# The second FFN's first six chunks: every engine takes one chunk per rank, prepared one ahead

### Which function is being tuned?

```python
x = x + conv_attention(ctx, ctx, layernorm(x))            # L0
x = x + ffn_top2_of_8(layernorm(x))                       # first FFN
x = x + softmax_attention(layernorm(x), ctx)              # L1
xf = layernorm(x).reshape(1024, 256)                      # second FFN from here on
scores = sigmoid(xf @ gate_w.T)                           # 32 experts
idx = top6(scores, within the 4 best of 8 groups of 4)    # six experts for each token
w = 2.5 * chosen / sum(chosen)
for e in range(32):                                       # w11, w33: 128 x 256, w22: 256 x 128 for each expert
    act = silu(xf @ w11[e].T) * (xf @ w33[e].T)
    y += c[:, e] * (act @ w22[e].T)                       # c is w where e was chosen, else 0
x = x + y + shared_expert(xf)                             # f32 throughout
```

### What was edited?

In the second FFN only chunk 0 is prepared ahead of the first step. Steps 0 to 3 each prepare one chunk, s + 1; step 4 prepares chunks 5 and 6, and step 5 prepares chunk 7, from which point the distance is two again. TensorE does up(s), down(s - 1), turn(s + 1) in steps 1 to 3; in step 4 up(4), down(3), turn(5), down(4), turn(6); in step 5 up(5), turn(7). ScalarE does silu(s), take_y(s - 1), high_parts(s + 1) in steps 1 to 3, and in step 4 also take_y(4) and high_parts(6). In SyncE's step 3 the up weights of chunk 5 and the down weights of chunk 4 are asked for ahead of the wait for the last rows, and the rows of chunk 5 after it. The first FFN computes as it did; the branches are only written differently.

```diff
--- before.py
+++ after.py
@@ -320,13 +320,21 @@
 
 
             def ahead_of(r, prepare):
-                if n == 0 and r < 2:
-                    for t in range(2 * r):
-                        prepare(t)
-                else:
-                    prepare(r)
+                for t in range(2 * r) if r < 2 else (r,):
+                    prepare(t)
 
             return ahead_of
+
+
+
+        def by_rank(n, i, r):
+
+            return n == 1 and isinstance(i, int) and 4 * i + r < TOPK1
+
+        def prepares(i, r):
+
+
+            return ((1,), (1,), (1,), (1,), (1, 2), (2,))[4 * i + r]
 
         def is_zero(count):
 
@@ -544,7 +552,16 @@
                     here, later, region = held[0]
                     own, own_later = (upe == 1 and is_pre(n, s + t) for t in (0, 2))
                     down_src = None if own else of_unit(down_d, here, r % upe)
-                    if not (last and r >= 2):
+                    if n == 1 and first and r == 3:
+
+                        sp.wait_ge(f.w_split, 2)
+                        load(up_raw[1][:], of_unit(up_d, TOPK1 - 1, 0), f.up_in[1])
+                        sp.wait_ge(f.down_done, 1)
+                        load(down_raw[0][:], of_unit(down_d, TOPK1 - 2, 0), f.down_in[0])
+                        sp.wait_ge(f.x_split, 2)
+                        wait_sent(TOPK1 - 1)
+                        load(rowbuf[1][0:TILE[n], 0:TILES[n]], rows_of(TOPK1 - 1), f.rows_in[1])
+                    elif not (last and r >= 2):
                         c, first_unit, _, cslot, _ = chunk_of(n, i, r, 2)
                         slot, _ = step_slot(i, r, 2)
                         up_src, rows_src = None if own_later else of_unit(up_d, later, r % upe), rows_of(region)
@@ -563,7 +580,7 @@
                             load(rowbuf[cslot][0:TILE[n], 0:TILES[n]], rows_src, f.rows_in[cslot])
                         if not own_later and not (first and r < 2):
                             load(up_raw[slot][:], up_src, f.up_in[slot])
-                    if not first and not own:
+                    if not first and not own and not (n == 1 and isinstance(i, int) and s == TOPK1 - 2):
                         sp.wait_ge(f.down_done, s - 3)
                         load(down_raw[r][:], down_src, f.down_in[r])
 
@@ -860,7 +877,8 @@
                     last.then_inc(f.y_made, 1)
 
                 high_parts(0, 0, 0)
-                high_parts(0, 1, 0)
+                if n == 0:
+                    high_parts(0, 1, 0)
 
                 def step(i, r, first, last):
                     s = 4 * i + r
@@ -869,8 +887,16 @@
                     act.wait_ge(f.up_done, s + 1)
                     nc.scalar.activation(silu_g[r % 2][:, 0:CHUNK[n]], gate_up(n, r % 2)[0][:, 0:CHUNK[n]], ACT.Silu)\
                         .then_inc(f.silu_made, 1)
+                    if by_rank(n, i, r):
+                        if 0 < s < TOPK1 - 1:
+                            take_y(i, r, -1)
+                        high_parts(i, r, prepares(i, r)[0])
+                        if s == TOPK1 - 2:
+                            take_y(i, r, 0)
+                            high_parts(i, r, 2)
+                        return
                     if first:
-                        if r and not (n == 0 and r == 2):
+                        if r and r != 2:
                             take_y(i, r, -1)
                         ahead_of(r, lambda t: high_parts(i, t, 2))
                         return
@@ -1422,7 +1448,8 @@
                                             ALU.subtract).then_inc(f.w_split, 1)
 
                 low_parts(0, 0, 0)
-                low_parts(0, 1, 0)
+                if n == 0:
+                    low_parts(0, 1, 0)
 
                 def step(i, r, first, last):
                     s = 4 * i + r
@@ -1442,7 +1469,10 @@
                     else:
                         ins = nc.vector.tensor_tensor(out, sg, up_v, ALU.mult)
                     ins.then_inc(f.hid_made, 1)
-                    if first:
+                    if by_rank(n, i, r):
+                        for ahead in prepares(i, r):
+                            low_parts(i, r, ahead)
+                    elif first:
                         ahead_of(r, lambda t: low_parts(i, t, 2))
                     elif not (last and r >= 2):
                         low_parts(i, r, 2)
@@ -1821,19 +1851,27 @@
                     last.then_inc(f.down_done, 1)
 
                 turn_rows(0, 0, 0)
-                if upe == 1:
-                    turn_rows(0, 1, 0)
-
-                def turn_later(i, r):
-                    c, first_unit, _, _, _ = chunk_of(n, i, r, 2)
+
+                def turn_later(i, r, ahead=2):
+                    c, first_unit, _, _, _ = chunk_of(n, i, r, ahead)
                     back = (1, 2)[n]
                     if first_unit and not (isinstance(c, int) and c < back):
                         pe.wait_ge(f.x_split, c - back + 1)
-                    turn_rows(i, r, 2)
+                    turn_rows(i, r, ahead)
 
                 def step(i, r, first, last):
+                    if by_rank(n, i, r):
+                        s = 4 * i + r
+                        up(i, r, first)
+                        if 0 < s < TOPK1 - 1:
+                            down(i, r, -1)
+                        turn_later(i, r, prepares(i, r)[0])
+                        if s == TOPK1 - 2:
+                            down(i, r, 0)
+                            turn_later(i, r, 2)
+                        return
                     if first:
-                        if n == 0 and r == 2:
+                        if r == 2:
                             down(i, r, -1)
                             up(i, r, first)
                         else:
```

### Where does the old version spend its time?

How to read it: one execution, slowest core, us unless ns; L and a number is a source line. 1 busy time by engine, 2 the same in 40 slices (tenths; PEclk the granted TensorE clock), 3 DMA queues, 4 the chain that set the end, 5 groups by cost and what they waited for, 6 DMA issues and landing times.

```text
span 406.4 us, 5245 instructions
## 1 busy us (share of the span) xinstructions
PE 288.7 (71%) x1471; PEld 217.2 (53%) x1471; DVE 256.8 (63%) x758; ACT 167.9 (41%) x368; POOL 211.9 (52%) x238
## 2 busy tenths in 40 slices
PE   0899975610689999439899396583579999999600
PEld 0444433310679888126466174462559999999400
DVE  4499998570253443275886878788644576566366
ACT  1500003530255554525636534220265888878400
POOL 2577751037533465410511077767773777778840
PEclk9999995655599999958967778789596999999955
DMA  7556799703386651599979222325459765898598
GB/s 242 157 145 177 175 284 297 232 35 110 119 219 187 203 174 44 155 272 326 320 226 373 88 79 92 107 89 177 148 178 323 219 170 149 251 276 276 171 370 292
DMA packets 66062, 80.56 MB, mean 198 GB/s; under 512 B 7643, under 2 KB 55061, under 8 KB 66035
## 3 DMA queue, kind: packets, MB, share of 16 engines
q1 hardware_dynamic: 56547, 62.45, 52.6%
q0 software_dynamic: 7296, 16.93, 12.0%
q10 hardware_dynamic: 2192, 0.86, 0.8%
HBM read 43.70 MB, written 38.01 MB: 201 GB/s over the span
## 4 chain that ended last, share of the span: by engine, by line
PE 51%; DVE 14%; POOL 12%; DMA 10%; issue 7%; ACT 3%; POOLq 1%; SPq 0%; ACTq 0%; DVEq 0%
PE banks L1817 9%; POOL rows_s L688 9%; PE banks L1664 5%; PE banks L1665 5%; PE banks L1666 5%; PE banks L1784 4%; DMA y_s<-y_sb,place 4%; PE banks L1645 4%; PE banks L1646 3%; PE banks L1647 3%; PE banks L1674 2%; POOL y_s L726 2%; DMA rowbuf<-rows_s 2%; PE banks L1910 2%; DVE stats L1012 2%
## 5 line engine op out<-in xcount | busy, mean ns | idle before, releaser
L726 POOL DMA_INDIRECT y_s<-y_sb,place x88 | 90.8, 1031 | 47.5 <-issue 23.7
L688 POOL DMA_INDIRECT rows_s<-staged,slot_i x64 | 64.6, 1009 | 57.1 <-DVE staged L1168 38.8
L1664 PE MATMUL banks<-xT_hi,w_hi 128*128 128x224 f32 (+1 forms) x192 | 64.0, 334 | 8.1 <-DVE w_lo L1421 7.9
L1665 PE MATMUL banks<-xT_lo,w_hi 128*128 128x224 f32 (+1 forms) x192 | 56.6, 295 | 0.0
L1666 PE MATMUL banks<-xT_hi,w_lo 128*128 128x224 f32 (+1 forms) x192 | 56.4, 294 | 0.0
L1784 PE MATMUL banks<-ident,rowbuf 112*128 112x112 f32 (+1 forms) x176 | 25.7, 278 | 28.2 <-DMA rowbuf<-rows_s 23.8
L1664 PEld LDWEIGHTS banks<-xT_hi,w_hi 128*128 128x128 f32 x192 | 38.6, 201 | 13.3 <-DVE w_lo L1421 10.1
L1817 PE MATMUL banks<-down_raw,hid 128*104 128x256 f32 (+1 forms) x176 | 44.8, 386 | 0.3 <-issue 0.2
L765 ACT ACTIVATE h_sb<-x_sb,shift,rstd 128x256 f32<-128x256 f32 x22 | 11.7, 590 | 68.4 <-DVE shift L1027 68.4
L857 ACT ACTIVATE y_sb<-banks,meta 112x256 f32<-112x256 f32 (+1 forms) x88 | 36.4, 472 | 7.3 <-PE banks L1817 6.9
L1665 PEld LDWEIGHTS banks<-xT_lo,w_hi 128*128 128x128 f32 x192 | 38.5, 200 | 0.9
(11 more groups left out here) (241 smaller groups left out, 595.8 us busy)
## 6 DMA issues: line engine op xcount, KB each, us to landing
rows_s<-empty SPq DMA_DIRECT2D x5, 2730.0 KB
up_raw<-in_up SPq DMA_DIRECT2D x38, 256.0 KB, 4.7
rowbuf<-rows_s SPq DMA_DIRECT2D x32, 227.5 KB, 3.3
down_raw<-in_down SPq DMA_DIRECT2D x38, 128.0 KB, 4.4
rows_s<-empty SPq DMA_DIRECT2D x7, 633.8 KB
rowbuf<-rows_s SPq DMA_DIRECT2D x8, 316.9 KB
toep<-filt_s SPq DMA_DIRECT2D x16, 128.0 KB, 3.1
h_sb<-y_s SPq DMA_DIRECT2D x4, 512.0 KB, 5.0
```

Source lines behind the costliest of these rows:

```text
L688: nc.gpsimd.indirect_dma_start(out=rows_s, out_offset=bass.IndirectOffsetOnAxis(ap=slot_i[:, k, b:b + 1], axis=0), in_=staged[:, b, k % BU ...
L726: nc.gpsimd.indirect_dma_start(out=y_s[n], out_offset=bass.IndirectOffsetOnAxis(ap=place[slot][0:TILE[n], t:t + 1], axis=0), in_=y_sb[slot ...
L1664: nc.tensor.matmul(out, wh, xh, start=start, stop=False)
L1665: nc.tensor.matmul(out, wh, xl, start=False, stop=False)
```

### How long did it take before?

| what | value |
|---|---|
| time, median of 3 runs | 410.81 us (408.56 to 410.82) |
| the profiled execution's own time | 408.29 us |
| its span | 406.4 us |
| PE busy | 288.7 us (71%) |
| DVE busy | 256.8 us (63%) |
| POOL (GpSimd) busy | 211.9 us (52%) |
| ACT (ScalarE) busy | 167.9 us (41%) |

### What was predicted before the run?

Once all rows are in, TensorE bounds the second FFN (busy 10.00 of 10 us), so up(5)'s start counts: 9 to 10 us late, perhaps 1 us absorbed by GpSimd's scatters, giving 419.5 us, range 413.5 to 426.0.

### Did it help?

Slower: a run takes 2.4% more time than it did.

| what | before | after |
|---|---|---|
| time, median of 10 runs each | 410.81 us (408.34 to 412.62) | 422.18 us (417.46 to 425.08) |
| ratio to before, 95% interval | | 1.0238 (1.0191 to 1.0285) |
| the profiled execution's own time | 408.29 us | 416.68 us |
| its span | 406.4 us | 414.8 us |
| PE busy | 288.7 us (71%) | 290.4 us (70%) |

The kernel became slower by 2.4%. The engines do the same work; the profiled execution lost 8.4 us, and all of it lies between the first and the sixth step of the second FFN.

A forecast was written before the change was run, and what follows sets the result against it.

The forecast's parts named there:

- a serial chain: Second FFN, early steps: up(s), down(s - 1), take_y, high parts, low parts before up(s + 1); 5.1 us a step at full clock.
- The clock: TensorE, idle half of each cycle, gets a lower granted clock: up near 2.6, down 1.7, cycle about 7 us.
- a mixture of 5.1 and 7 us cycles: Four cycles before up(5): between all at 5.1 us (6 us late) and all at about 7 us (14 us late).
- up(5) late by 9 to 10 us: Start of up(5) in the second FFN, expected 9 to 10 us later than 310.97 us in the kernel before.
- GpSimd's queue of scatters: At the end, GpSimd's scatters, 7.56 of 10 us busy, absorb perhaps 1 us of up(5)'s lateness.
- The change wants up(4) and down(3) done inside that wait, worth about 2.5 us.: TensorE's 2.86 us wait for the last rows, until 304.97 us, would hold up(4) and down(3); worth about 2.5 us.
- The earlier weights save nothing.: SyncE's earlier weight requests gain nothing, since the rows of chunk 5 come at 304.97 us, long before up(5).

### Why was the prediction right, and where its terms were off?

The kernel went from 410.81 to 422.18 us (ratio 1.0238, 1.0191 to 1.0285); 419.5 us was forecast, with a range of 413.5 to 426.0 us and slower by over 1% as the likely case. The mechanism that was forecast is the one that the runs show; the sum came near in part by luck. Below, up(s) and down(s) are TensorE's two products for chunk s; turn, high parts and low parts prepare a chunk; take_y scales a result out of PSUM.

- **The main cause: a serial chain.** The prediction said that with one chunk prepared ahead, and down(s - 1) and take_y(s - 1) standing before the high parts of chunk s + 1, every step becomes one chain of 5.1 us. The trace after has it at 5.16 us at full clock, and 30.49 us from up(0) to up(5), where the kernel before took 19.80 us. With the chunk's turn and high parts moved ahead of down and take_y, and nothing else altered, the cycle fell to 3.95 us, the interval to 22.02 us and the time to 1.0050 of before. With only SyncE's transfers put back to their old order the kernel took 420.42 us (1.0279), with the interval at 30.51 us. So the order on the compute engines makes the loss, and most of it comes not from the distance of one as such but from what stands in front of the preparation.
- **The clock.** The prediction let the granted clock fall in the gaps and took a mixture of 5.1 and 7 us cycles. Measured: one of 6.20, one of 5.16, two of 6.79 us; in the last two up ran on matmuls of 0.41 us in place of 0.28, and the windows show a mean clock of 0.68 and 0.84 there. With extra matmuls in the gaps the clock was 1.00, every cycle 5.15 us, the stretch from up(0) to up(5) 26.22 us, and the time 416.24 us (1.0138): of the 10.7 us that this stretch grew by, 4.3 us are the clock's and 6.4 us the bare chain's. The Trainium skill, page "TensorE: Matmul & The Clock Gate", section "A second HAM failure mode: psum-queue depth-cycling", tells of a kernel that cycles through PSUM banks, in which short and frequent idle times between groups of matmuls sent the clock back and forth between its two levels. The trace agrees that short gaps are enough: after one of 2.30 us the matmuls of up(3) were back at 0.41 us, and with most of each gap filled they stayed at 0.28.
- **up(5) late by 9 to 10 us, in part luck.** It was 9.87 us late in the profiles. But the prediction chose a value between 6 us (all cycles at full clock) and 14 us (all at half) from no row: the four cycles behind up(1) took 320.27 - 295.33 = 24.94 us, 6.2 us each. Two smaller terms were off: up(1) was put at 296.3 us and came at 295.33, and up(5) of the kernel before was put at 310.97 us, the end of down(3) in the chain, while its first matmul starts at 310.40. up(0), which was to stay at 290.60 us, came at 289.78.
- **The step that was mis-sized: "9 to 10 us late ... of which GpSimd's queue of scatters absorbs perhaps 1 us".** The queue absorbed 0.2 us: up(7) was 8.53 us late and the last scatter 8.34 us. The 1.3 us that were given back lie ahead of it, in steps 5 and 6, where down(4) was already done and the clock was full, while the kernel before came out of its wait for rows at half clock.
- **The median missed by 2.7 us.** The sum, 8.7 us, fits the profiled executions (408.29 to 416.68, 8.4 us) and not the medians (11.4 us; the ratio 1.0238 would be 9.8 us). Half of the executions after took 422.0 to 425.1 us with a mean granted clock of 0.821 to 0.834, the other half 416.7 to 419.3 us with 0.837 to 0.846. With the gaps filled the four executions were 412.95 to 416.78 us. That points to more cycles at half clock in the slower half; no execution of that half was profiled, so it is not shown.
- **"The change wants up(4) and down(3) done inside that wait, worth about 2.5 us."** The wait is TensorE's 2.86 us for the last rows in the kernel before. As a shift of up(5) the size was right (2.4 us in the kernel before with only the turn of chunk 5 put behind them), as a gain in time it was wrong: 1.3 us were left at up(6), 0.6 us at the last scatter, and the ratio was 0.9986 (0.9951 to 1.0021). There was next to nothing to win at this place.
- **"The earlier weights save nothing."** SyncE's part of the change asks for the weights of chunks 4 and 5 ahead of the last rows. That it saves nothing holds as far as the runs can tell. Inside the whole change the stretch from up(0) to up(5) is 30.49 us with SyncE's part and 30.51 us without it, and the ratios 1.0238 and 1.0279 have intervals that overlap. SyncE's part put alone into the kernel before gave 408.78 us against 409.06 us; its ratio, 0.9952 (0.9919 to 0.9984), leaves out the two longest of ten executions (412.57 and 413.43 us), and the means of all are 409.34 and 409.54 us.

### What carries over to other kernels?

Before shortening the distance between preparation and use, write down one step's order on every engine and follow what the next step's first instruction waits for: with a distance of one, everything that stands before the preparation in any in-order engine is in the chain. If the distance must be one, the preparation goes first and the draining of results second (8.5 us over the first five steps here, about half of it through the clock: with the draining first and TensorE's gaps filled they took 26.22 us, with the preparation first 22.02 us). And a wait of 2.9 us in the trace is worth what remains of it at the end: here filling a wait for rows of 2.86 us moved the next step by 2.4 us and the kernel by nothing that could be measured.

### What did the runs show of the hardware?

Between the gaps of 2.0 to 2.3 us, with TensorE working 2.9 to 4.5 us from one to the next, the granted clock fell to its lower level and returned more than once: up(2) ran on matmuls of 0.28 us, up(3) and up(4) on matmuls of 0.41 us, up(5) on 0.28 us again. Six 128-column f32 matmuls in each gap (1.52 us of work), leaving 0.95 us idle, held it at full level from up(1) on, and the kernel with useless extra work on TensorE was faster (416.24 us) than the one without (422.18 us; 420.42 us with the old order of the transfers). The extremes of ten executions lay 7.6 us apart after and 4.3 us before, but also 7.0 us apart with SyncE's part alone, where these gaps are not there; so the spread can't be put down to them.
